# A macaron block on one core: routing of the first FFN's last group beside its tiles, biases of q and k in ScalarE's copies, and the attended rows added by GpSimd

**Profile.** One profiled execution on the slowest core, in us unless ns is written; L12 is line 12 of the kernel. 1 busy time (PEld: TensorE's weight loads), 2 busy tenths in 40 slices (PEclk: granted clock), 3 DMA queues, 4 the chain that ended last, 5 costly groups with the idle time before them and its releaser, 6 DMA issues.

```text
span 502.8 us, 13174 instructions
## 1 busy us (share of the span) xinstructions
PE 425.5 (85%) x3914; PEld 402.6 (80%) x3914; DVE 324.3 (64%) x1229; ACT 347.3 (69%) x1004; POOL 267.5 (53%) x288
## 2 busy tenths in 40 slices
PE   2899409999999999836797986777799999999994
PEld 1899409999999999824576764666699999999994
DVE  0647775666666666513879899789586855555551
ACT  0422207888888888516789888655598888888882
POOL 2037777777777766510000047272777777577654
PEclk9999999999999999956979799856799999999998
DMA  8981151264343111157000001012524135321110
GB/s 226 328 230 57 55 142 62 85 164 117 95 112 96 55 38 37 35 157 194 1 2 1 2 29 57 19 51 69 146 71 124 51 101 144 105 66 41 33 35 18
DMA packets 52740, 43.38 MB, mean 86 GB/s; under 512 B 9245, under 2 KB 47394, under 8 KB 52544
## 3 DMA queue, kind: packets, MB, share of 16 engines
q1 hardware_dynamic: 43312, 24.41, 19.1%
q0 software_dynamic: 8640, 17.52, 10.5%
q10 hardware_dynamic: 720, 0.60, 0.4%
HBM read 23.82 MB, written 19.62 MB: 86 GB/s over the span
## 4 chain that ended last, share of the span: by engine, by line
PE 73%; DVE 16%; ACT 4%; issue 2%; DMA 2%; POOL 1%; ACTq 0%; POOLq 0%; DVEq 0%; SPq 0%
PE classes L1056 25%; PE bank L1045 17%; PE classes L1045 9%; PE classes L1001 5%; PE bank L991 4%; PE bank L1035 3%; PE bank L1094 3%; DVE row_max L869 2%; DVE probs L871 2%; DVE stats_sb L590 2%; PE classes L1115 2%; ACT k_by_head L516 1%; DMA bqkv_sb<-in_b_qkv 1%; PE bank L1129 1%; DVE v_pairs L897 1%
## 5 line engine op out<-in xcount | busy, mean ns | idle before, releaser
L422 POOL DMA_INDIRECT sorted_rows<-x_sb,rows x128 | 123.7, 967 | 163.0 <-DVE rows L695 121.0
L1056 PE MATMUL classes<-w_sb,hT 128*128 x1136 | 149.4, 275 | 0.0
L1056 PEld LDWEIGHTS classes<-w_sb,hT 128*128 128x128 f32 x1136 | 137.7, 192 | 0.0
L459 ACT ACTIVATE hT<-bank,stage_w 128x128 f32<-128x128 f32 x380 | 109.0, 372 | 37.6 <-PE bank L1045 36.9
L1045 PE MATMUL bank<-xT,stage_w 128*128 128x128 f32 x760 | 102.9, 279 | 0.2 <-DVE xT L783 0.2
L1045 PEld LDWEIGHTS bank<-xT,stage_w 128*128 128x128 f32 x760 | 95.0, 196 | 0.5 <-issue 0.5
L477 ACT ACTIVATE stage_w<-w_pack 128x516 f32 x142 | 92.0, 652 | 0.6 <-issue 0.6
L783 DVE COPY xT<-bank 128x128 f32<-128x128 f32 x142 | 41.2, 291 | 77.4 <-PE bank L1035 75.4
L430 POOL DMA_INDIRECT out_x<-y_rows,tile_rows x71 | 70.6, 994 | 35.0 <-DVE y_rows L797 14.9
L430 POOL DMA_INDIRECT x<-y_rows,tile_rows x71 | 70.6, 994 | 32.4 <-DVE y_rows L805 11.4
L459 ACT ACTIVATE hT<-classes,stage_w 128x128 f32<-128x128 f32 x188 | 54.0, 374 | 14.0 <-PE classes L1045 14.0
(11 more groups left out here) (115 smaller groups left out, 521.7 us busy)
## 6 DMA issues: line engine op xcount, KB each, us to landing
tile_rows<-sorted_rows SPq DMA_DIRECT2D x142, 68.0 KB
x_sb<-x SPq DMA_DIRECT2D x16, 268.0 KB, 5.3
x_sb<-in_x SPq DMA_DIRECT2D x16, 256.0 KB, 5.2
w_pack<-in_w SPq DMA_DIRECT2D x1, 2048.0 KB, 9.2
w_sb<-in_w SPq DMA_DIRECT2D x1, 2048.0 KB, 12.0
sorted_rows<-x_sb,rows POOLq DMA_INDIRECT x128
sorted_rows<-filler SPq DMA_DIRECT2D x17, 68.0 KB, 5.5
x<-y_rows,tile_rows POOLq DMA_INDIRECT x71
```

What stands on the lines that cost most here:

```text
L422: pool.indirect_dma_start(out=sorted_rows, out_offset=bass.IndirectOffsetOnAxis(ap=rows[k][:, t:t + 1], axis=0), in_=x_sb[:, groups[k][0] ...
L459: last = nc.scalar.activation(hT[:, n % HIDDEN, c, :], bank[n % HIDDEN][:, c * P:(c + 1) * P], ACT.Relu, bias=stage_w[:, n % WEIGHT_SLOTS, ...
L1056: last = nc.tensor.matmul(bank[4 + n % 2][:, 0:D], hT[:, n % HIDDEN, c, :], w2_sb[:, bass.ds(expert[i], 1), c, :], start=(c == 0), stop=(c ...
```

**Timings so far.**

- median of 3 runs: 503.21 us (502.65 to 505.86)
- profiled execution: 504.68 us
- its span: 502.8 us
- PE, PEld busy: 425.5, 402.6 us (85%, 80%)
- DVE, ACT, POOL busy: 324.3, 347.3, 267.5 us (64%, 69%, 53%)
- first FFN, x_stage of the first tile: 74.90 us
- from 270 to 340 us (attention): DVE, PE, ACT, POOL busy: 61.83, 53.85, 53.08, 27.81 us
- PE's granted clock, 0 to 215, 270 to 340, 380 to 503 us: 1.00, 0.85, 0.98

**Reference program.**

```python
def ffn(x):                                   # top-1 of 8 experts, hidden size 512
    logits = x @ gate_w.T + gate_b
    top1 = argmax(logits)
    for e in range(8):
        h = relu(x @ w1[e].T + b1[e])
        out += where(top1 == e, h @ w2[e].T + b2[e], 0)

def attention(x):   # 16 heads of 8; head h sees tokens 4 n + (h % 4), n < 64, of each 256
    q, k, v = x @ Wq + bq, x @ Wkv + bkv
    probs = softmax(q @ k.T / sqrt(8))        # 64 x 64 for each head and segment
    return probs @ v                          # put back at those tokens, zero elsewhere

x = x + 0.5 * ffn(layernorm(x))
x = x + attention(layernorm(x))
x = x + 0.5 * ffn(layernorm(x))
```

**Patch.** In the first FFN, group 3 is picked and placed, and the tiles of groups 2 and 3 are listed, in DVE's loop over the tiles, as in the second FFN; its ranks go to another bank. In attention, ScalarE's copies of q and k add the biases; DVE's add of them is gone, and TensorE transposes from `qkv` itself. GpSimd adds the attended rows to x, the first eight chunks ahead of its scatter of group (1, 0) and one more behind each four rows; DVE takes the moments of a chunk one step later. DVE copies att_T in place of ScalarE. Placing, picking and listing in attention's steps come later or are spread over steps. The shape of `qkv`, the small loads of the biases, and the wait of GpSimd's first items are left out below.

```diff
+    seen = sum(groups[1, 0]) + 4
+    row = pool_no["rows", (1, 0), 0]
+    attended_ahead = {row: range(seen), **{row + 4 * (c - seen + 1): (c,) for c in range(seen, CHUNKS)}}
...
+            if k == (0, LAST):
+                return bank[3][:, 256:256 + n]
...
+            def add_attended(c):
+                pool.wait_ge(ctx_used, c + 1)
+                chunk = x_sb[:, c * R:(c + 1) * R, :]
+                theirs = bass.AP(chunk.tensor, chunk.offset,
+                                 [chunk.ap[0], [W + HEAD_DIM, R], [R * HEAD_DIM, CLASS_HEADS], [1, HEAD_DIM]])
+                nc.gpsimd.tensor_tensor(theirs, theirs, attended[:, c % 2].rearrange("p (r h) d -> p r h d", r=R),
+                                        ALU.add).then_inc(x2_ready, 1)
+
             for q, item in enumerate(pool_order):
+                for c in attended_ahead.get(q, ()):
+                    add_attended(c)
...
-                        nc.scalar.activation(qkv[:, r, :], bank[1][:, r * QKVG:r * QKVG + QKV], ACT.Copy,
+                        nc.scalar.activation(qkv[:, :, r, :], bank[1][:, r * QKVG:r * QKVG + QKV]
+                                             .rearrange("p (s n) -> p s n", s=3), ACT.Copy,
...
-                    nc.scalar.activation(q_T[:], bank[1][:, 0:P], ACT.Copy).then_inc(q_ready, 1)
+                    if j + 2 == 0:
+                        act.wait_ge(k_bias_ready, 1)
+                    nc.scalar.activation(q_T[:], bank[1][:, 0:P], ACT.Identity, bias=qk_bias[:, 0:1]).then_inc(q_ready, 1)
                     for h in range(CLASS_HEADS):
-                        last = nc.scalar.activation(k_by_head[:, h, :], bank[1][:, P:2 * P], ACT.Copy,
-                                                    scale=head_mask[:, h:h + 1])
+                        last = nc.scalar.activation(k_by_head[:, h, :], bank[1][:, P:2 * P], ACT.Identity,
+                                                    bias=k_bias[:, h:h + 1], scale=head_mask[:, h:h + 1])
                     last.then_inc(k_ready, 1)
-                if 0 <= j - 1 < CHUNKS:
-                    act.wait_ge(att_T_done, j)
-                    nc.scalar.activation(att_T[:], bank[0][:, 0:P], ACT.Copy).then_inc(att_T_copied, 1)
...
-                    if j == at + chunks:
+                    if j == at + chunks + 1:
...
+            def bias_by_head():
+                dve.wait_ge(qk_bias_loaded, 16 * R * 2)
+                nc.vector.tensor_scalar(k_bias[:], head_mask, qk_bias[:, 1:2], None, ALU.mult).then_inc(k_bias_ready, 1)
...
+                        dve.wait_ge(x2_ready, n - 1)
...
-                    dve.wait_ge(ctx_used, n + 1)
-
-                    chunk = x_sb[:, n * R:(n + 1) * R, :]
-                    theirs = bass.AP(chunk.tensor, chunk.offset,
-                                     [chunk.ap[0], [W + HEAD_DIM, R], [R * HEAD_DIM, CLASS_HEADS], [1, HEAD_DIM]])
-                    nc.vector.tensor_tensor(theirs, theirs, mine.rearrange("p (r h) d -> p r h d", r=R),
-                                            ALU.add).then_inc(x2_ready, 1)
-                    dve.wait_ge(x2_ready, n + 1)
-                    moments("ffn1", n)
+                if 0 <= j - 2 < CHUNKS:
+                    dve.wait_ge(x2_ready, j - 1)
+                    moments("ffn1", j - 2)
...
-                    if j == seen + 3:
+                    if j == seen + 4:
...
-                if 0 <= j + 2 < CHUNKS:
-                    n = j + 2
-                    dve.wait_ge(qkv_scaled, n + 1)
-                    nc.vector.tensor_tensor(qk[:].rearrange("p s r n -> p r s n"),
-                                            qkv[:, :, 0:2 * CLASS_CH].rearrange("p r (s n) -> p r s n", s=2),
-                                            bqkv_sb[:, :, 0:2 * CLASS_CH].rearrange("p r (s n) -> p r s n", s=2),
-                                            ALU.add).then_inc(qk_ready, 1)
                 if 0 <= j + 1 < CHUNKS:
                     shift(1)
                 if 0 <= j + 2 < CHUNKS:
                     n = j + 2
+                    dve.wait_ge(qkv_scaled, n + 1)
...
+                if 0 <= j - 1 < CHUNKS:
+                    dve.wait_ge(att_T_done, j)
+                    nc.vector.tensor_copy(att_T[:], bank[0][:, 0:P]).then_inc(att_T_copied, 1)
...
-            whole(list_tiles((0, 2)))
-            invert(("ffn0", 12))
-            whole(pick((0, 3)))
-            whole(place_rows((0, 3)))
-            whole(list_tiles((0, 3)))
+
+            def inverted(f):
+                invert((f"ffn{f}", groups[f, LAST][0]))
+                yield
+
+            def routing_beside_tiles(f, picking):
+
+                last = (f, LAST)
+                early = [list_tiles((f, LAST - 1))] * 11 + [inverted(f)] + [picking] * 7
+                late = [place_rows(last)] * 4 + [list_tiles(last)] * 11
+                chores = {}
+                for n, step in enumerate(early):
+                    chores.setdefault(1 + n // 2, []).append(step)
+                for n, step in enumerate(late):
+                    chores.setdefault(RANK_TILE + 2 + n // 2, []).append(step)
+                return chores
+
             dve.wait_ge(pack_loaded, 48)
-            experts(0, {})
+            experts(0, routing_beside_tiles(0, pick((0, LAST))))
...
-                    if j == seen:
+                    if j == seen + 1:
                         variance(("ffn1", at))
-                    if j == seen + 1:
+                    if j == seen + 2:
                         invert(("ffn1", at))
-                        whole(pick((1, g), True))
-                    if j == seen + 3 and (1, g) in spans and g < LAST - 1:
-                        whole(list_tiles((1, g)))
+                        picking = pick((1, g), True)
+                        some(picking, 3)
+                    if j == seen + 3:
+                        whole(picking)
+                    if (1, g) in spans and g < LAST - 1:
+                        if j == seen + 4:
+                            listing = list_tiles((1, g))
+                        if seen + 4 <= j < seen + 7:
+                            some(listing, 4)
...
-            early = ([list_tiles((1, LAST - 1))] * 11 + [inverted()] + [pick(last, True)] * 7)
-            late = [place_rows(last)] * 4 + [list_tiles(last)] * 11
-            chores = {}
-            for n, step in enumerate(early):
-                chores.setdefault(1 + n // 2, []).append(step)
-            for n, step in enumerate(late):
-                chores.setdefault(RANK_TILE + 2 + n // 2, []).append(step)
-            experts(1, chores)
+            experts(1, routing_beside_tiles(1, pick(last, True)))
...
-                    if j == sum(groups[1, g]) + 3:
+                    if j == sum(groups[1, g]) + 4:
...
-                    pe.wait_ge(qk_ready, j + 3)
+                    pe.wait_ge(qkv_scaled, j + 3)
                     for s in range(2):
                         last = nc.tensor.transpose(bank[1][:, s * P:(s + 1) * P],
-                                                   qk[:, s, :, :].rearrange("p r n -> p (r n)"), ident)
+                                                   qkv[:, s, :, :].rearrange("p r n -> p (r n)"), ident)
...
-            rank((0, 3))
             pe.wait_ge(w2_loaded, 16)
-            experts(0, {})
+            pe.wait_ge(routed, phase_no[0, LAST - 1] + 1)
+            experts(0, {RANK_TILE: lambda: rank((0, LAST))})
```

More of the change, by code:

```diff
@@ L207, in macaron_kernel @@
         gate_rows = sb("gate_rows", [P, E])
+        qk_bias = sb("qk_bias", [P, 2])
+        k_bias = sb("k_bias", [P, CLASS_HEADS])
         gate_by_class = sb("gate_by_class", [P, R, E])
@@ L268, in macaron_kernel @@
         V_SLOTS = 3
-        qkv = sb("qkv", [P, R, QKV])
-        qk = sb("qk", [P, 2, R, CLASS_CH])
+        qkv = sb("qkv", [P, 3, R, CLASS_CH])
         q_T = sb("q_T", [P, P])
@@ L285, in macaron_kernel @@
         gate_rows_loaded, gate_ready = sem("gate_rows_loaded"), sem("gate_ready")
+        qk_bias_loaded, k_bias_ready = sem("qk_bias_loaded"), sem("k_bias_ready")
         att_T_done, att_T_copied = sem("att_T_done"), sem("att_T_copied")
@@ L305, in macaron_kernel @@
         y_summed = sem("y_summed")
-        qkv_done, qkv_scaled, qk_ready, v_ready = sem("qkv_done"), sem("qkv_scaled"), sem("qk_ready"), sem("v_ready")
+        qkv_done, qkv_scaled, v_ready = sem("qkv_done"), sem("qkv_scaled"), sem("v_ready")
         qkT_done, q_ready, k_ready = sem("qkT_done"), sem("q_ready"), sem("k_ready")
@@ L350, in _ @@
                                  gate_w[channel:channel + HEAD_DIM, :]).then_inc(gate_rows_loaded, 16)
+                for s in range(2):
+                    sp.dma_start(qk_bias[r * CLASS_CH:(r + 1) * CLASS_CH, s:s + 1],
+                                 b_qkv[r:r + 1, s * CLASS_CH:(s + 1) * CLASS_CH].rearrange("o c -> c o")
+                                 ).then_inc(qk_bias_loaded, 16)
             sp.wait_ge(fillers_made, 2)
@@ L754, in list_tiles, with some @@
                 yield
```

(26 more changed lines are left out.)

**Forecast.** The sum was carried by the first FFN's start, attention steps bound by DVE at about 6.2 us, and the second FFN's start: +3.5 - 6.5 + 3.5, near zero, so 503.5 us, no change; range 495.5 to 510.

**After the run.** Slower: a run takes 1.1% more time than it did.

The changed kernel took 514.84 us (median of 10 runs, 507.06 to 517.75), the kernel before 504.53 us beside it (10 runs, 502.65 to 506.6). The ratio is 1.0111, with a 95% interval of 1.006 to 1.0162: slower by about 1%. The forecast was 503.5 us, with 495.5 to 510.

What follows compares the result with a forecast made beforehand.

Steps and rivals of the forecast that it cites:

- +3.5 us for the first FFN: First FFN: group 3 placed only at tile 15, outputs of x1 start and end later; about +3.5 us.
- -6.5 for attention: Attention: DVE sets the step and loses two adds for one copy, 0.34 to 0.38 us over some 18 steps; about -6.5 us.
- +3.5 for the start of the second FFN: Second FFN: group 1's last four rows scattered behind the add of chunk 14, so loads come later; about +3.5 us.
- the prediction's own end, 219 to 221 us: First FFN: 71 outputs of x1 from 123 us at 1.37 to 1.40 us each end at 219 to 221 us.
- the silence on ScalarE: Attention: DVE takes a copy of about 0.30 us from ScalarE; no cost named for ScalarE's copies of q and k.
- The upper end, 510 us: Attention: DVE waits for x2 in eight steps at 0.5 us, outputs at 1.42 us each; slower by over 1%, chance 0.28.

Runs made afterwards that it cites:

- first FFN's part alone: The kernel before with only the first FFN's routing of the last group moved beside the tiles; 513.46 us against 505.3, ratio 1.0178.
- attention part alone: The changed kernel with the first FFN put back as it was, serial routing included; 505.45 us against 505.3, ratio 0.9985.
- the kernel with the last add first: The attention part alone with routing one step earlier, and GpSimd's add of chunk 15 ahead of group 2's rows; 501.54 us against 505.39, ratio 0.9933.

**Why the prediction was wrong.**

**The main cause.** The changed kernel took 514.84 us (median of 10 runs, 507.06 to 517.75) against 504.53, where 503.5 us and no change were predicted. In the first FFN, GpSimd works through one fixed order: all row sets of all groups, then the 71 outputs. With the last group routed beside the tiles, its rows were not known when GpSimd reached them: in the changed kernel GpSimd stood idle 13.26 us (93.5 to 106.8 us) while outputs of tiles that were already done waited behind the rows. At 1.26 us for a set of rows and 1.39 us for an output, GpSimd did not catch up with the tiles: its last output of x1 moved from 215.78 to 225.86 us. The first FFN's part alone made the kernel slower, 513.46 us against 505.3 (ratio 1.0178, 1.0108 to 1.0247); the attention part alone made no difference (505.45 against 505.3). And with 14 outputs put ahead of the last group's rows, nothing else altered, the changed kernel took 503.9 us against 505.3, with the last output at 213.84.

The prediction summed three terms: +3.5 us for the first FFN, -6.5 for attention and +3.5 for the start of the second FFN. In the two profiles the last output of x1 came 10.1 us later, the stretch from the first to the last attended was 2.6 us shorter, and the distance from the last attended to the first tile of the second FFN 3.8 us longer. So the first two terms failed, in size.

**First FFN: right mechanism, mis-sized.** The prediction said that GpSimd would idle and its outputs end late, and gave this +3.5 us. In the profile of the changed kernel it was +10.1, in that of the first FFN's part alone +5.6, and that part alone cost 8.2 us of the kernel's time. The outputs' pace was as said (1.39 us against 1.37 to 1.40). By the prediction's own end, 219 to 221 us, the term was +3.2 to +5.2, so +3.5 took it near its low end. What failed is the start: the last group's first rows were put at 103 us and the first output at 123 us; they came at 106.80 and 128.27 (104.72 and 125.82 with the first FFN's part alone). DVE's one stream held the routing. It stood 4.86 us at the stage of tile 16 for a load that SyncE issues only behind the last rows of group 2, a wait for which the prediction had no term; then it placed the group in pieces between tiles, the last at 106.35 us, and TensorE was granted 0.74 of its clock from 100 to 105 us, after its own gap.

The prediction also took the start of attention to keep its distance from the last output. With the first FFN's part alone the first attended came 7.1 us later where the last output had come 5.6 us later. There and in the changed kernel TensorE had no work from 215 to 225 us and was granted 0.50 of its clock (1.2 of 2.4 GHz) from 235 to 245 us; in the kernel before it had 2.86 us of work from 215 to 225, and was granted 0.60 from 225 to 235 and 0.83 from 235 to 245. That this is where the 1.5 us lies wasn't tested.

**Attention: a second limit beside DVE.** The prediction took DVE as busy throughout, took 0.34 to 0.38 us off each of 18 steps, gave ScalarE's copies no cost, and got -6.5 us. With the attention part alone, the time from the first to the last attended fell by 4.1 us (107.7 to 103.6). DVE was busy 93.75 us of those 107.7 before, and the stretch holds 15 distances between steps, for which the same saving gives 5.1 to 5.7 us. The step that failed is the silence on ScalarE: its copies of q and k became Identity with a bias. With the attention part alone q_T's mean went from 278 to 382 ns, and in the changed kernel a set of four k_by_head from 1.04 to about 1.40 us on the chain of waits, five times nearly 0.1 us a step. From the changed kernel's chain (start, us, engine, tile, line), and DVE's waits for the scores from 245 to 355 us (total, times, longest), before and changed:

```profile
287.70 0.26 ACT q_T L542
287.96 1.39 ACT k_by_head L544 x4
```

```profile
DVE row_max L869 <- PE classes L1115: 2.1, 2, 1.6
```

```profile
DVE row_max L897 <- PE classes L1146: 12.0, 7, 3.0
```

TensorE's waits for k_by_head, in the same windows:

```profile
PE bank L1094 <- ACT k_by_head L516: 4.6, 10, 0.6
```

```profile
PE bank L1125 <- ACT k_by_head L544: 13.9, 13, 2.0
```

Before, DVE's waits of this kind came to 2.1 us, now 12.0 (7.1 from 245 to 345 us with the attention part alone): ScalarE and the scores behind it had become a limit beside DVE. With plain copies, which leave the biases of q and k out, the same stretch took 97.0 us, 10.7 us less than before and 6.6 less than with the biases. So without the dearer copies the attention part saved more than predicted, and with them more than half of that was gone. Two things are not separated: how much of the 6.6 us is TensorE's, whose granted clock was 0.85 in place of 0.81, and how much of the 10.7 us came from the lighter DVE and how much from the copy of 0.30 us a step that ScalarE gave up. The Trainium skill, page "ScalarE: Activation LUTs", section "What ACT_TABLE_LOAD costs", says that each operand given as a pointer to one value per partition adds about 93 ns to an ACTIVATE. The trace agrees roughly: q_T, which gained one such operand, went from 278 ns before to 382 ns, and with the operand left out again it took 309 ns. By the page's figure the five copies of a step cost an estimated 0.47 us more.

**Second FFN: size right, reason in part.** The prediction gave +3.5 us. The distance from the last attended to the first tile grew from 2.8 to 6.6 us in the changed kernel (6.7 with the attention part alone), +3.8 to +3.9. The prediction's reason was that rows are scattered late, behind GpSimd's adds, so that the load comes late. With the attention part alone DVE waited 2.22 us for that load; the rest of the 3.9 us is not that wait. With the routing one step earlier the loads came 8.5 us sooner, but the distance was still 7.3 us, because in that kernel GpSimd's last add stood behind four row sets and DVE's last moments waited 3.9 us for it. With that add also ahead of the rows it was 3.3 us, and the kernel took 501.54 us against 505.39 (ratio 0.9933, 0.9901 to 0.9964).

**The range.** The upper end, 510 us, came from waits of DVE on GpSimd's adds during attention, with slower outputs; among DVE's waits from 245 to 355 us in the changed kernel there is none for GpSimd. The way to a loss lay in a term that the sum already held: the idle time of the engine that ended the stage, for which 5 us more of delay had no room.

**What stays open.** Why the changed kernel's runs spread over 507.06 to 517.75 us, where those before spread over 4 us.

**What to carry to other kernels.**

When routing or any other producer is moved beside the main loop, look first at the in-order queue that consumes it: whatever stands behind the now late item waits too, and what the queue can't catch up by the end of the stage is lost; here 13.3 us of idle time moved the last output by 10.1 us, and 11.5 us of it by 5.6. Put finished work ahead of the item that is late. When work is taken off the busiest engine, cost what the next engine pays for it with that engine's own durations: here 0.07 to 0.1 us on each of five copies a step took back up to 6.6 of 10.7 us. An add handed to an engine that also starts transfers waits behind those transfers; place the last one ahead of them.

**What the runs showed that was not expected.**

GpSimd's add was cheap, 0.455 us for 128x128 with two inputs, and was no limit itself; its place in the order was.

A low clock of TensorE ahead of the first FFN's tiles went with no loss of time that the runs show. From the page of the kernel with the last add first:

```profile
span 497.3 us, 13168 instructions
...
PEclk9755558999999999966889997985799999999999
```

It shows about half the clock in slices 3 to 6 (some 25 to 75 us), as the changed kernel's page does, where the kernel before has 9 throughout; yet this was the shortest profiled span with all of the computation in place, 497.3 us. Its last output of x1 came at 214.47 us, before that of the kernel before (215.78). In that stretch GpSimd issues one set of rows each 1.26 us at either clock. No run changed this clock alone.
